# First layer's cross attention: the transposed weights copied by ScalarE, and the last tiles reordered

### What is the reference?

```python
sim = einsum('bhid,bhjd->bhij', fq(q, dq, 128, 8), fq(k, dk, 128, 8)) * SCALE
attn = softmax(sim, axis=-1)
out = einsum('bhij,bhjd->bhid', fq(attn, dw, 0, 8), fq(v, dv, 128, 8))   # fq: round(x/d)+zp, clip to 0..255
x = out.reshape(b, n, D) @ wo + bo + x
a, g = split(ln(x) @ ff_w1 + ff_b1, 2)
x = a * gelu(g) @ ff_w2 + ff_b2 + x
```

### What was edited?

ScalarE now makes the 16-bit weights with the scale 1/d, so VectorE's multiplication by d goes. The copy of the transposed weights goes from VectorE to ScalarE, in two halves of eight heads: relu(1024 + 255 - t) is 255 less the clipped weight. The values come negated as well, and one product of a tile of 255 with the values is added before the heads' products, so that the sum is the same. VectorE normalises the second batch before the first tile's sums. The first batch's output scaling goes ahead of the last tile, its transposes and projection into TensorE's last steps (bank 6 in place of 0 and 1), and the first feed-forward chunk between the last two products with the values. The loops of ScalarE and VectorE are written out.

```diff
-                nc.scalar.activation(x16[:], xnr[r], ACT.Copy, bias=H16).then_inc(x_16, 1)
+                nc.scalar.activation(x16[:], xnr[r], ACT.Copy, bias=H16, scale=rscal[:, 7:8]).then_inc(x_16, 1)
+            def from_top(v, half):
...
+                nc.scalar.activation(xpT[:, half * (H // 2) * P:(half + 1) * (H // 2) * P],
+                                     ps[0:M, 4 + half, :].bitcast(FP16), ACT.Relu, bias=above[0:M, :], scale=-1.0)\
+                    .then_inc(done, 1)
...
+            for v in range(4, B * NB):
+                cross_exp(v, v % 2)
+                cross_top(v - 2)
+                if v == B * NB - 1:
+                    out_T(2)
+                cross_16(v - 1, (v - 1) % 2)
             cross_16(B * NB - 1, 1)
+            cross_top(B * NB - 2)
             norm_out(4)
-            out_T(3)
+            cross_top(B * NB - 1)
...
+                for half, made in enumerate((x_evac0, x_evac1)):
+                    if half == HV // 8:
+                        mm(ps[:, 6 + b, row + HV * DH:row + P], top[:], v2i[:, b, HV * DH:P], start=True, stop=False)
+                    pe.wait_ge(made, v + 1)
+                    for h in range(8 * half, 8 * half + 8):
+                        at = row + h * DH
+                        vals = v2n if h >= HV else v2i
+                        t = mm(ps[:, 6 + b, at:at + DH], xpT[:, h * P:(h + 1) * P],
+                               vals[:, b, h * DH:(h + 1) * DH], start=(h < HV), stop=(h < HV or h == H - 1))
...
                 if v == B * NB:
-                    pe.wait_ge(x_sub, B * NB)
+                    out_proj(2, wsq["L0_xattn_a2_wo"][:])
+                if v >= 2:
+                    cross_T(v - 2)
+                if v == B * NB - 1:
                     out_T(2)
...
+            norm_T(4)
+            cross_T(B * NB - 1)
+            cross_pv(B * NB - 2)
+            pe.wait_ge(ld["ff"], 32)
+            pe.wait_ge(x_sub, B * NB)
+            first_product(0, (0,))
+            cross_pv(B * NB - 1)
...
+            first_product(0, (1,))
             out_T(3)
-            first_product(0, (0, 1))
+            first_product(0, (2,))
             out_proj(3, wsq["L0_xattn_a2_wo"][:])
-            first_product(0, (2, 3))
+            first_product(0, (3,))
...
-                ts(xtmp[:], xsum[:], scal[:, 7:8], None, ALU.mult).then_inc(x_chain, 1)
...
-                ts(xpT.rearrange("m (k n) -> m k n", k=2), ps[0:M, 4:6, :].bitcast(FP16), H16, 255.0,
-                   ALU.subtract, ALU.min).then_inc(x_evac, 1)
...
-            cross_step(1, 1, False)
+            shifted(1, x_scores, x_max, x_exp, x_sub)
+            norm_apply(3)
+            cross_rec(0, 0)
             cross_step(2, 0)
-            norm_apply(3)
             add_bias(1, BIASES[1], 4, 4)
             cross_step(3, 1)
             quantise_q0(1)
-            with dve.Fori(2, NB) as k:
-                cross_step(2 * k, 0)
-                cross_step(2 * k + 1, 1)
+            for v in range(4, B * NB - 1):
+                cross_step(v, v % 2)
+            dve.wait_ge(x_pv, NB)
             output0(0, 1)
+            cross_step(B * NB - 1, 1)
             cross_rec(B * NB - 1, 1)
-            cross_evac(B * NB - 2)
             dve.wait_ge(o_wo, 3)
-            residual(0, ps[:, 1, :])
+            residual(0, ps[:, 6, :])
             norm_stats(4, EPS0)
-            cross_evac(B * NB - 1)
             norm_apply(4)
```

More of the change, by code:

```diff
@@ L42 @@
 H16 = 1024.0
+TOP = 255.0
+TOP2 = struct.unpack("<f", struct.pack("<HH", 0x437F, 0x437F))[0]
+HV = 0
 BIG = 1.0e30
@@ L150, in build @@
         v2i = sb("v2i", [M, B, P], BF16)
+        v2n = sb("v2n", [M, B, P], BF16)
+        top = sb("top", [M, P], BF16)
         kT1 = sb("kT1", [P, B * M])
@@ L158, in build @@
         x16 = sb("x16", [P, H, M], FP16)
+        above = sb("above", [P, 1])
         xmax = sb("xmax", [P, H])
-        xsum = sb("xsum", [P, H])
-        xtmp = sb("xtmp", [P, H])
+        xsum = sb("xsum", [P, 2, H])
         xrec = sb("xrec", [P, 2, H])
@@ L219, in build @@
         ctx_Ts = sem("ctx_Ts")
-        x_scores, x_max, x_sub, x_exp, x_chain, x_norm, x_16, x_T, x_evac, x_pv = (sem("x_" + n) for n in
-            ["scores", "max", "sub", "exp", "chain", "norm", "16", "T", "evac", "pv"])
+        x_scores, x_max, x_sub, x_exp, x_chain, x_norm, x_16, x_T0, x_T1, x_pv = (sem("x_" + n) for n in
+            ["scores", "max", "sub", "exp", "chain", "norm", "16", "T0", "T1", "pv"])
+        x_evac0, x_evac1, c_top, c_neg = (sem(n) for n in ["x_evac0", "x_evac1", "c_top", "c_neg"])
         y_scores, y_max, y_sub, y_exp, y_T, y_evac, y_pv, y_ox, y_oT, y_rec, y_norm = (sem("y_" + n) for n in
@@ L255, in glue_banks @@
                 return 6 + b, 6 + b
+            if stage == 2 and b == 0:
+                return 6, 6
             if stage == 4 and b == 1:
@@ L430, in _ @@
             pool.memset(v1x[:], 1.0).then_inc(k_rest, 1)
+            pool.memset(top[:].bitcast(F32), TOP2).then_inc(c_top, 1)
+            pool.memset(above[:], H16 + TOP).then_inc(c_top, 1)
             def l1_constants():
@@ L470, in normalise @@
             def normalise(v, r):
-                pool.wait_ge(x_chain, 3 * v + 3)
+                pool.wait_ge(x_chain, 2 * v + 2)
                 if not (isinstance(v, int) and v < 2):
@@ L476, in normalise @@
                     .then_inc(x_norm, 1)
+            rstd_of(3)
             normalise(0, 0)
-            rstd_of(3)
             normalise(1, 1)
@@ L612, in _ @@
                     integers(7, k2T[:], width=B * M)
+                    act.wait_ge(qclip, 8)
+                    nc.scalar.activation(v2n[:].rearrange("m b n -> m (b n)"), qt2[0:M, 0:B * P], ACT.Copy,
+                                         bias=RND, scale=-1.0).then_inc(c_neg, 1)
                     integers(8, v2i[:].rearrange("m b n -> m (b n)"), rows=M, width=B * P)
@@ L633, in cross_16, with cross_top @@
                 if not (isinstance(v, int) and v == 0):
-                    act.wait_ge(x_T, v)
-                nc.scalar.activation(x16[:], xnr[r], ACT.Copy, bias=H16).then_inc(x_16, 1)
+                    act.wait_ge(x_T1, v)
+                nc.scalar.activation(x16[:], xnr[r], ACT.Copy, bias=H16, scale=rscal[:, 7:8]).then_inc(x_16, 1)
+            def from_top(v, half):
+                made, done = (x_T0, x_evac0) if half == 0 else (x_T1, x_evac1)
+                act.wait_ge(made, v + 1)
+                if not (isinstance(v, int) and v == 0):
+                    act.wait_ge(x_pv, v)
+                nc.scalar.activation(xpT[:, half * (H // 2) * P:(half + 1) * (H // 2) * P],
+                                     ps[0:M, 4 + half, :].bitcast(FP16), ACT.Relu, bias=above[0:M, :], scale=-1.0)\
+                    .then_inc(done, 1)
+            def cross_top(v):
+                for half in range(HV // 8, 2):
+                    from_top(v, half)
             out_T(1)
+            act.wait_ge(c_top, 2)
             cross_exp(0, 0)
@@ L642, in _ @@
             cross_exp(2, 0)
+            cross_top(0)
             cross_16(1, 1)
@@ L646, in _ @@
             integers(10, qi[:, feat(1)])
+            cross_top(1)
             cross_16(2, 0)
[L648 to L653, removed]
+            for v in range(4, B * NB):
[4 more added lines that the diff above has]
+                cross_16(v - 1, (v - 1) % 2)
             cross_16(B * NB - 1, 1)
+            cross_top(B * NB - 2)
             norm_out(4)
-            out_T(3)
+            cross_top(B * NB - 1)
             for b in range(B):
@@ L664, in _ @@
                                          bias=cols[:, COL_B1_0 + NC + c:COL_B1_0 + NC + c + 1]).then_inc(f_act, 1)
+                    if n == 0:
+                        out_T(3)
                     if n == NC + 2:
@@ L967, in cross_T @@
                 pe.wait_ge(x_16, v + 1)
[L968 to L972, removed]
-            def cross_pv(v):
[L975 to L979, removed]
+                for half, (free, made) in enumerate(((x_evac0, x_T0), (x_evac1, x_T1))):
+                    if v:
+                        pe.wait_ge(free, v)
+                    for h in range(8 * half, 8 * half + 8):
+                        t = pe.transpose(bank16(4 + half)[0:M, (h % 8) * P:(h % 8 + 1) * P], x16[:, h, :], ident16[:])
+                    t.then_inc(made, 1)
+            def cross_pv(v):
+                b = v // NB
+                row = (v % NB) * P
+                if v == 0:
+                    pe.wait_ge(c_top, 2)
+                    pe.wait_ge(c_neg, 1)
+                for half, made in enumerate((x_evac0, x_evac1)):
+                    if half == HV // 8:
+                        mm(ps[:, 6 + b, row + HV * DH:row + P], top[:], v2i[:, b, HV * DH:P], start=True, stop=False)
+                    pe.wait_ge(made, v + 1)
+                    for h in range(8 * half, 8 * half + 8):
+                        at = row + h * DH
+                        vals = v2n if h >= HV else v2i
```

(24 more changed lines are left out.)

### What did one profiled run look like?

The page is one execution under the profiler, slowest core; times in us unless marked ns, Lnnn a source line. Parts: engine busy times, 40 slices in busy tenths (PEclk is TensorE's granted clock), DMA queues, the critical chain, the costliest instruction groups (busy, mean ns, idle before and its releaser), DMA issues.

```text
span 458.7 us, 9179 instructions
## 1 busy us (share of the span) xinstructions
PE 343.1 (75%) x3257; PEld 214.0 (47%) x3257; DVE 323.6 (71%) x607; ACT 248.1 (54%) x562; POOL 137.5 (30%) x185
## 2 busy tenths in 40 slices
PE   3687776877668652544698877989989997789686
PEld 1244444544445441333555643445544554556564
DVE  4798999899999868799746546887670215756441
ACT  2386887798768713434242430014658783777542
POOL 4056566588667734123401421000000000000000
PEclk9798989899989855555679978999999999999999
DMA  7418431000000000000000277720000000000001
GB/s 201 125 49 268 141 102 17 0 2 1 2 1 1 1 1 0 0 1 1 0 2 0 70 165 185 144 53 0 1 2 10 1 1 1 1 1 1 1 1 46
DMA packets 16506, 18.41 MB, mean 40 GB/s; under 512 B 1404, under 2 KB 15918, under 8 KB 16174
## 3 DMA queue, kind: packets, MB, share of 16 engines
q1 hardware_dynamic: 16452, 17.89, 14.9%
q10 hardware_dynamic: 16, 0.00, 0.0%
HBM read 9.43 MB, written 3.77 MB: 29 GB/s over the span
## 4 chain that ended last, share of the span: by engine, by line
PE 41%; DVE 32%; issue 11%; ACT 8%; POOL 5%; DVEq 1%; POOLq 0%; ACTq 0%
DVE nmax L1433 7%; PE ps L1162 4%; PE ps L1147 4%; DVE nm L1606 3%; PE ps L1056 3%; PE ps L817 3%; DVE xmax L1524 3%; DVE share L1446 3%; ACT arena L582 3%; PE ps L1126 2%; PE ps L1102 2%; DVE xhat L1356 2%; POOL share L424 2%; PE ps L910 2%; PE ps L1242 2%
## 5 line engine op out<-in xcount | busy, mean ns | idle before, releaser
L424 POOL TENSOR_SCALAR share<-arena,prec 128x512 f16<-128x512 f32 x128 | 90.5, 707 | 57.3 <-ACT prec L574 51.1
L582 ACT ACTIVATE arena<-ps,nmax 128x512 f32<-128x512 f32 x128 | 86.9, 684 | 31.7 <-DVE nmax L1433 31.3
L1433 DVE TENSOR_REDUCE nmax<-ps 128x2 f32<-128x1024 f32 x64 | 77.7, 1215 | 4.8 <-PE ps L910 4.6
L411 POOL TENSOR_TENSOR rstd<-vareps,neghalf 128x4 f32<-128x4 f32 x12 | 12.1, 1012 | 192.2 <-DVE vareps L1349 192.1
L910 PE MATMUL ps<-k_st,q_st 128*128 128x512 bf16 x128 | 49.8, 415 | 11.1 <-ACT arena L582 9.1
L923 PE MATMUL ps<-ident,share 128*128 128x128 f16 x512 | 42.2, 230 | 5.9 <-POOL share L424 5.4
L1446 DVE TENSOR_SCALAR share<-ps 128x1024 bf16<-128x1024 f16 x64 | 43.4, 679 | 2.5 <-PE ps L923 2.4
L923 PEld LDWEIGHTS ps<-ident,share 128*128 128x128 f16 x512 | 35.2, 103 | 15.9 <-issue 6.7
L935 PE MATMUL ps<-vi,share 128*128 128x8 bf16 x512 | 22.9, 168 | 19.2 <-DVE share L1446 18.1
L1648 DVE TENSOR_REDUCE nm<-ps 128x128 f32 (+1 forms) x64 | 28.4, 487 | 9.3 <-PE ps L1128 9.1
L1606 DVE TENSOR_REDUCE nm<-ps 128x4 f32<-128x512 f32 (+3 forms) x16 | 23.4, 1489 | 12.5 <-PE ps L1105 12.5
(11 more groups left out here) (198 smaller groups left out, 694.0 us busy)
## 6 DMA issues: line engine op xcount, KB each, us to landing
q_st<-scr_q SPq DMA_DIRECT2D x6, 384.0 KB
k_st<-scr_k SPq DMA_DIRECT2D x6, 384.0 KB
k_st<-zeros SPq DMA_DIRECT2D x1, 2048.0 KB, 10.9
k_st<-zeros SPq DMA_DIRECT2D x1, 1536.0 KB, 8.0
scr_i<-q_st SPq DMA_DIRECT2D x2, 384.0 KB, 2.6
scr_k<-share SPq DMA_DIRECT2D x5, 128.0 KB, 2.4
scr_k<-arena SPq DMA_DIRECT2D x5, 128.0 KB, 6.8
x<-in_x SPq DMA_DIRECT2D x2, 256.0 KB, 2.9
```

The lines of the kernel that those rows point to most:

```text
L424: w = pool.tensor_scalar(p16[:, r, j, q, :], pexp[:, r, j, q, :], prec[:, j, q:q + 1], H16, ALU.mult, ALU.add)
L582: nc.scalar.activation(pexp[:, r, j, q, :], ps[:, 2 * j + q, :], ACT.Exp, bias=nmax[:, j, q:q + 1], accum_out=psums[:, j, q:q + 1]).then_i ...
L1433: nc.vector.tensor_reduce(nmax[:, j, :], ps[:, 2 * j:2 * j + 2, :], AX.X, ALU.max, negate=True)\
```

### How long did it take before?

| | before |
|---|---|
| median of 3 runs | 460.6 us (460.52 to 462.6) |
| the profiled execution: its time, its span | 460.41 us, 458.7 us |
| VectorE busy, 165 to 195 / 195 to 215 / 215 to 236 us | 25.10 / 19.47 / 12.42 us |
| ScalarE busy in the same stretches | 10.67 / 7.74 / 7.46 us |
| TensorE busy in the same stretches | 12.47 / 8.86 / 14.58 us |
| GpSimd busy in the same stretches | 7.72 / 6.74 / 5.51 us |
| TensorE's granted clock, share of full speed | 0.50 / 0.50 / 0.61 |

### What happened to the run time?

New time over old: 0.9883, so faster.

The changed kernel took 456.12 us (median of 4 runs, 454.51 to 459.74) against 461.6 us of the kernel before in the same rounds (460.52 to 462.77): ratio 0.9883, 95% interval 0.9843 to 0.9923, by that ratio 5.4 us faster (3.6 to 7.2).

| | before | after |
|---|---|---|
| the profiled execution: its time, its span | 460.41, 458.7 us | 459.74, 458.0 us |
| VectorE busy, 165 to 195 / 195 to 215 / 215 to 236 us | 25.10 / 19.47 / 12.42 | 24.42 / 16.60 / 8.85 |
| ScalarE busy | 10.67 / 7.74 / 7.46 | 15.54 / 17.71 / 11.43 |
| TensorE busy | 12.47 / 8.86 / 14.58 | 12.95 / 12.94 / 16.80 |
| GpSimd busy | 7.72 / 6.74 / 5.51 | 8.01 / 9.64 / 3.24 |

What follows compares the result with a forecast made beforehand. VectorE bound the 5.84 us tile step; after the change TensorE's order would, at 5.3 to 5.4. Step, start and end effects put the gate some 4 us earlier, the rest untouched: 456.5 us, range 453.8 to 459.0; no full sum given.

Steps and rivals of the forecast that it cites:

- The step of 5.3 to 5.4 us, set by TensorE's order: Middle tiles: scores stand behind transposes waiting for the 16-bit copy; the loop takes 10.6 us for two tiles, before 5.84 a step.
- ScalarE's two copies: Tile step on ScalarE: two copies of 77x1024 at 1.1 us each, about 5 us with exponential and 16-bit copy, not binding.
- the slower end that was feared: Copies at 1.8 us each bind ScalarE's step at over 6.4 us, giving about 464 us; chance of slower 0.06.
- About 1.5 us more at the start: First tiles: second batch's normalisation ahead of the first sums, its copy off the way, brings about 1.5 us.
- One output scaling moved before the last tile costs 0.75 us: Before the last tile: moving one output scaling there costs 0.75 us.
- The residual about 5 us earlier, half lost again: Stage end: first batch's residual, at 224.51 before, about 5 us earlier; half lost as remaining transposes stand behind its normalisation.
- The gate some 4 us earlier: Gate at 240.68 before, following the second batch's residual and starting the feed-forward's second product, comes some 4 us earlier.
- the terms named up to the last tile: Some 2 us back over the last four steps, about 1.5 more at the start, 0.75 lost to the moved output scaling.
- The rest is untouched: Everything beyond the gate that starts the second product keeps its time, so the forecast is 456.5 us.

### Why was the prediction right?

The forecast was 456.5 us, from a gain of some 4 us that was expected as an earlier start of the feed-forward's second product. That start came 4.28 us earlier in the profile, and the kernel took 456.12 us, by its ratio 5.4 us less than the kernel before in the same rounds (3.6 to 7.2). That the total came within 0.4 us is partly luck: the kernel before took 461.6 us in these rounds, 1.0 us more than the forecast started from, and the traces do not account for the whole 5.4 us. Places in the stage are counted from the first tile's row maximum on VectorE, where a tile's work on that engine begins.

- **The main cause is that VectorE lost 1.4 us of work a tile, the copy of the transposed weights (1.2 us) and the multiplication (0.23 us), in a stage whose middle tiles it ran without a gap.** With these two moves alone, the first and last tiles in their old order, the kernel was 2.6 us faster, ratio 0.9943 (0.9914 to 0.9972), and the feed-forward's second product began 3.34 us earlier. How much of this is the copy is not shown by the times, since the multiplication was not tried by itself. With the copies put back on VectorE and the rest of the change kept, the three steps from the fifth to the eighth tile took 16.97 us without the output scaling among them, against 17.63 before and 15.84 with the change, so of the time saved in a middle step the copy is the larger part. But that kernel was still 2.9 us faster than the one before, and its second product began only 0.27 us later than with the whole change, since its eighth maximum came 2.40 us later, but the way from there to the second batch's output scaling took 18.40 us in place of 20.53.
- **The second cause is the start:** the second batch's normalisation ahead of the first tile's sums, alone, gave 1.9 us (ratio 0.9959, 0.9939 to 0.9978). Its interval overlaps that of the first cause, and at the second product its trace shows only 0.33 us of it, so the order of the two rests on the traces, and the rest of the 1.9 us is open. The two add up to 4.5 us; together, with the last tiles in their old order, they measured 0.9895, 4.9 us.
- **The step of 5.3 to 5.4 us, set by TensorE's order, was right.** From the fifth to the eighth row maximum the kernel took 15.84 us, 5.28 a step, and with the next scores issued between the halves of the transposes 14.91 us. A step set by ScalarE's load would not have become shorter by that.
- **ScalarE's two copies were estimated at 1.1 us each; the pair took 2.09 to 2.11 us,** so the slower end that was feared, at 1.8 us each, did not come. The Trainium skill, page "ScalarE: Activation LUTs", section "What ACT_TABLE_LOAD costs", gives 280 ns and 0.833 ns an element for an activation with a bias from memory, and an overlap of about 93 ns, which would make an estimate of 2.17 us for two; the trace is within 4% of it. The same section has some 93 ns for a further operand from memory: the 16-bit copy, which now reads its scale, went from 1.23 to 1.32 us.
- **"About 1.5 us more at the start" was a little small:** the fifth tile's maximum came 2.03 us earlier (0.93 with the new start alone, 1.09 with the copies' and the multiplication's moves alone). With the old start and everything else of the change it came 0.95 later than that, since the normalisation then took 3.07 us beside GpSimd's multiplication in place of 1.11 ahead of the sums.
- **"One output scaling moved before the last tile costs 0.75 us" was wrong.** It took 0.66 us and cost nothing: with the scaling behind the last tile's subtraction the eighth maximum came at the same 43.24 us, VectorE then waiting 0.57 us for the scores.
- **"The residual about 5 us earlier, half lost again" had the right direction and too small a size:** the first batch's residual came 7.05 us earlier, the second batch's output scaling only 1.72. On the way from that scaling to the second batch's residual 2.82 us came back, as one chunk of the feed-forward had gone ahead of it. The order of the last tiles alone showed that this is no gain: the first batch's residual 4.16 us earlier, the second batch's output scaling 1.85 later, the second product 0.70 earlier but taking 4.78 us in place of 3.84, and the time unchanged (1.0017, 0.9997 to 1.0037). That the scaling comes late because the last transposes wait for the first batch's normalisation (TensorE idle for 2.84 us) and the last product with the values stands behind a feed-forward chunk is read from the trace; neither was tried by itself.
- **"The gate some 4 us earlier" fits, but was not added up:** the terms named up to the last tile, 2 and 1.5 less 0.75, make 2.75 us, where the eighth maximum came 3.82 us earlier, and what the end would add to them was not worked out. It added 0.46 us, up to the second product.
- **"The rest is untouched" was the weak sentence.** The second product, with the same instructions, took 4.65 us in place of 3.84. From the residual behind the feed-forward to the last one, with the same instructions, the profiled executions took 194.06 us before and 197.82 after, and 193.99 to 199.19 with parts of the change undone or altered. TensorE's granted clock differs there: between 430 and 440 us of the profile it was full before and 0.66 after. The same ten microseconds before the change and after it (TensorE's busy time comes first, the clock third from the end):

```profile
430.00:440.00 10.00, 7.19 (x70) 4.84 (x69) 5.28 (x21) 4.04 (x7) 1.01 (x1) 1.00 0.00 0
```

```profile
430.00:440.00 10.00, 8.53 (x30) 5.48 (x31) 3.35 (x11) 3.35 (x5) 0.79 (x1) 0.66 0.00 0
```

There 2.33 us went, from one residual to the next (12.08 us in place of 9.75). Of the changed kernel's four executions, which lie 5.2 us apart, the profiled one was the slowest and had the lowest mean granted clock, 0.866 against 0.891 to 0.909; this hides the gain in its profile. Whether the change makes stretches at the low clock likelier behind the stage is open.

### What carries over to other kernels?

Where one engine runs without a gap, taking work off it gives back only the distance to the next bound, and that can be a loop through several engines that no busy time shows: here the copy and the multiplication were 1.4 us of VectorE's work a tile, and the step fell by 0.6, because the next scores stood behind the transposes in TensorE's order; issued between the two halves of the transposes they took another 0.3 off it. When two batches share the end of a stage, find the one whose work starts what follows; bringing the other forward, at its cost, gave nothing here. Work that is dropped beside a move should be tried by itself, or the two cannot be told apart. Time such a change in several rounds and read where its gain arises from points in the stage, since the part of the kernel that was not changed moved by up to 5.2 us from one profile to another, about the whole gain.

### What did the runs show of the hardware that was not expected?

The feed-forward's second product is the same 32 matrix products in every kernel. With the last tiles in their old order TensorE stood idle for 1.6 us just before it, waiting for VectorE's normalisation of the second batch, and the product took 3.84 us in all four profiles (before, and three kernels with that order). With the new order TensorE came to that wait earlier and stood 2.83 us, and the product took 4.65, 4.73, 4.78, 5.47 and once 3.84 us: the granted clock was 0.77 of full speed around it in the whole change (238 to 243 us) and 1.00 before (243.5 to 247.5 us), so 1.2 GHz in place of 2.4 for part of it. In four of the five profiles getting ahead on TensorE went with a lower clock; the fifth, which stood as long and kept the full clock, shows that the wait alone does not decide it.

VectorE's four normalising operations took 1.11 us as a rule, and 3.07 us in both kernels with the copies on ScalarE and the old start, where they started 0.2 us ahead of a GpSimd multiplication of 2.25 us and ended 0.6 us behind it. In the kernel with only the old start put back, the second of the four took 2.39 us: it began 0.06 us ahead of the multiplication and ended 0.08 us behind it, and the third began at the multiplication's end. The Trainium skill, page "SBUF — State Buffer", section "SBUF: two separate sides", has it that VectorE, in some modes, and GpSimd take a shared pair of ports in turns, each for a whole instruction, with the other stopped; the trace agrees in that the second operation ended, and the third started, only with the multiplication's end. No run here shows that these operations work in such a mode, and one row speaks against a full stop: in the kernel before, the first of the four began 0.25 us ahead of such a multiplication's end and took 0.33 us, no longer than the third and fourth (0.34 us). The cause of the 3.07 us stays open.
